# Other slots for the front stages of the first four images and the second pair, other slots for the preparation of w1, and loads of stacks ahead of sendings

## What was changed

Tables of slots replace the shifts. Image 0's `v` moves from slot 7 to 3 and its `get`s one slot earlier; image 1's `tr1` to `kt` move two slots later, its `v` from 9 to 7; the fronts of images 2 and 3 move one to two slots later. Of pair 1 the second and third large dot products, the small ones, sums, gates and scaling move two to four slots later, its last merge stages by none. Pair 2's deeper splits move five slots later. w1 is prepared in slots 31 to 36 instead of 1 to 6. The queue of SyncE issues `get`s ahead of `put`s of the same slot. The first PE work that shares `ps_h` gets the waits that the new place of the sum needs.

```diff
-FRONT_SHIFT = {1: -6, 3: -4}
+OWN = {0: dict(v=3, v_out=4, get_q=4, get_k=5),
+       1: dict(load_h=-5, ln1_stats=-3, ln1_rstd=-2, ln1_norm=0, tr1=3, n1_out=4, qt=5, q_out=6, kt=6, k_out=7, put_q=6, put_k=7,
+               get_q=7, get_k=8, v=7, v_out=8),
+       2: dict(load_h=9, ln1_stats=13, ln1_rstd=14, ln1_norm=15, tr1=16, n1_out=17, qt=18, q_out=19, kt=19, k_out=20, put_q=20,
+               put_k=21, get_q=22, get_k=23, v=24, v_out=25),
+       3: dict(load_h=13, ln1_stats=15, ln1_rstd=16, ln1_norm=18, tr1=20, n1_out=21, qt=22, q_out=23, kt=23, k_out=24, put_q=24,
+               put_k=25, get_q=26, get_k=27, v=28, v_out=29)}
...
-DOT_SHIFT = {1: 3}
+PAIR_OWN = {1: dict(dot0=-9, dot1=-5, dot2=-4, dots_2=0, dots_3=1, sums=2, logits=2, expo=3, gates=3, scale_deep=3, scale_1_0=4,
+                    scale_1_1=4, scale_1_2=4, merge_3=4, merge_2=5, merge_lo=5, merge_hi=6, merge_even=6, merge_odd=6, h_store=7),
+            2: dict(wave_2=-1, wave_3=1)}
...
 W_GROUPS = (dict(max=-20, sum=-17, scale=-10, split=-9, matrices=(0, 3)),
-            dict(max=1, sum=3, scale=3, split=6, matrices=(3, 4)))
+            dict(max=31, sum=34, scale=34, split=35, matrices=(3, 4)))
 W2_SLOT = 8
-FLOOR_SLOT = 5
+FLOOR_SLOT = -8
...
+                        if (i := image_at(slot, f"get_{name}")) is not None:
+                            sp.wait_ge(put_done[t][i % 2], 48 * (i // 2 + 1))
+                            if i >= STACK_BUFS:
+                                sp.wait_ge(S["sb_done"], DUOS * (i - STACK_BUFS + 1))
+                            src = qk_dram[t, i % STACK_BUFS].rearrange("g r j t -> (g r) j t")
+                            sp.dma_start(stack[t][:, i % STACK_BUFS], src).then_inc(got[t][i % 2], 16)
+
+                    for t, name in enumerate("qk"):
                         if (i := image_at(slot, f"put_{name}")) is not None:
...
+                        if slot > W_GROUPS[1]["sum"]:
+                            pe.wait_ge(S["w_scale_in"], 2)
                         attend(i, g)
```

More of the change, by code:

```diff
@@ L50 @@
            relu2=46, relu3=47, down=48, mlp=49, out_add=50, store=51)
-FRONT = ("load_h", "ln1_stats", "ln1_rstd", "ln1_norm", "tr1", "n1_out", "qt", "q_out", "kt", "k_out", "put_q", "put_k",
-         "get_q", "get_k", "v", "v_out")
-FRONT_SHIFT = {1: -6, 3: -4}
+LAST = IMAGES - 1
+OWN = {0: dict(v=3, v_out=4, get_q=4, get_k=5),
[5 more added lines that the diff above has]
+               put_k=25, get_q=26, get_k=27, v=28, v_out=29)}
 TOFF = dict(x_load=-45, wave_cols=-40, wave_rows=-39, wave_2=-38, wave_3=-36, dot0=-28, dot1=-26, dot2=-25, dots_2=-22,
@@ L57 @@
             scale_1_2=-12, merge_3=-14, merge_2=-13, merge_lo=-12, merge_hi=-11, merge_even=-10, merge_odd=-10, h_store=-9)
-DOT_SHIFT = {1: 3}
-LAST = IMAGES - 1
-TAIL = {LAST - 1: dict(ln2_stats=147, ln2_rstd=148, ln2_norm=149, tr2=151, n2_out=152, up0=153, up1=154, up2=155, up3=156,
+PAIR_OWN = {1: dict(dot0=-9, dot1=-5, dot2=-4, dots_2=0, dots_3=1, sums=2, logits=2, expo=3, gates=3, scale_deep=3, scale_1_0=4,
+                    scale_1_1=4, scale_1_2=4, merge_3=4, merge_2=5, merge_lo=5, merge_hi=6, merge_even=6, merge_odd=6, h_store=7),
+            2: dict(wave_2=-1, wave_3=1)}
+OWN.update({LAST - 1: dict(ln2_stats=147, ln2_rstd=148, ln2_norm=149, tr2=151, n2_out=152, up0=153, up1=154, up2=155, up3=156,
                        relu0=154, relu1=155, relu2=156, relu3=157, down=158, mlp=159, out_add=160, store=161),
         LAST: dict(res=153, ln2_stats=154, ln2_rstd=154, ln2_norm=155, tr2=157, n2_out=158, up0=159, up1=160, up2=161, up3=162,
-                   relu0=160, relu1=161, relu2=162, relu3=163, down=163, mlp=164, store=165)}
+                   relu0=160, relu1=161, relu2=162, relu3=163, down=163, mlp=164, store=165)})
 FIRST_SLOT = min(TOFF.values())
-LAST_SLOT = max(TAIL[LAST].values())
+LAST_SLOT = max(OWN[LAST].values())
 W_GROUPS = (dict(max=-20, sum=-17, scale=-10, split=-9, matrices=(0, 3)),
-            dict(max=1, sum=3, scale=3, split=6, matrices=(3, 4)))
+            dict(max=31, sum=34, scale=34, split=35, matrices=(3, 4)))
 W2_SLOT = 8
-FLOOR_SLOT = 5
+FLOOR_SLOT = -8
 CONST_SLOT = -11
@@ L91, in slot_of @@
 def slot_of(name, i):
-    if name in TAIL.get(i, ()):
-        return TAIL[i][name]
-    return 8 * i + OFF[name] + (FRONT_SHIFT.get(i, 0) if name in FRONT else 0)
+    return OWN.get(i, {}).get(name, 8 * i + OFF[name])
 def image_at(slot, name):
@@ L109, in quarter_at, with pair_slot, sums_before @@
     return (i, g) if not rest and 0 <= i < IMAGES else None
+def pair_slot(name, k):
+    return PAIR_OWN.get(k, {}).get(name, TOFF[name] + 16 * k)
 def pair_at(slot, name):
[L113 to L116, removed]
+    return next((k for k in range(PAIRS) if pair_slot(name, k) == slot), None)
+def sums_before(slot):
+    return sum(pair_slot("sums", k) < slot for k in range(PAIRS))
 def issued(slot, name, per=1):
@@ L464, in body @@
                                                      parts[t][:, part]).then_inc(put_done[t][i % 2], 16)
[L466 to L472, removed]
                     if (i := image_at(slot, "load_h")) is not None:
@@ L1018, in body @@
                             pe.wait_ge(S["row_ready"], n)
-                        if (n := sum(TOFF["sums"] + 16 * k < slot for k in range(PAIRS))):
+                        if (n := sums_before(slot)):
                             pe.wait_ge(S["logits_in"], n)
+                        if slot > W_GROUPS[1]["sum"]:
+                            pe.wait_ge(S["w_scale_in"], 2)
                         attend(i, g)
@@ L1041, in body @@
                             pe.wait_ge(S["w_ready"], 1)
-                        if k == 2:
+                        if slot > W_GROUPS[1]["sum"]:
                             pe.wait_ge(S["w_scale_in"], 2)
@@ L1054, in body @@
                                 pe.wait_ge(S["w_ready"], 1)
-                            if (m := sum(TOFF["sums"] + 16 * k < slot for k in range(PAIRS))):
+                            if (m := sums_before(slot)):
                                 pe.wait_ge(S["logits_in"], m)
+                            if (m := issued(slot, "mt")):
+                                pe.wait_ge(S["row_ready"], m)
+                            if quarters:
+                                pe.wait_ge(S["heads_t_ready"], quarters)
                             mm(w_sum_ps, ones[:], w_abs[:], start=True, stop=True).then_inc(S["w_sum_done"], 1)
```

## What the kernel has to compute

```python
# x: 16 images of 256x256
cur = x
for level in range(3):                       # Haar wavelet analysis
    cur, h, v, d = dwt2(cur); details.append((h, v, d))
rec = cur * sigmoid(cur.reshape(B, -1) @ Wa + ba)[:, :, None]
for (h, v, d), (Wd, bd) in zip(reversed(details), det_params):
    w = softmax(stack([h, v, d]).reshape(B, -1) @ Wd + bd)
    rec = idwt2(rec, h * w[:, 0], v * w[:, 1], d * w[:, 2])
h = rec                                      # 16 x 256 tokens x 256 features
# attention in chunks of 64 tokens, each against the chunk before, itself and the next; 16 heads of 16
h = h + window_attention(layernorm(h), Wq, bq, Wk, bk, Wv, bv)
hq, wq, bq = fp8(relu(layernorm(h) @ w1.T + b1)), fp8(w2), f16(b2)
h = h + f16(hq @ wq.T + bq)
```

## The kernel as it stood

| what | value |
|---|---|
| median of three runs | 468.3 us |
| the profiled execution | 469.37 us, span 467.6 us |
| PE busy | 382.1 us (82%) |
| DVE busy | 315.1 us (67%) |
| ACT busy | 292.4 us (63%) |
| POOL busy | 241.1 us (52%) |
| mean granted TensorE clock | 0.942 |
| chain that ended last | PE 55%, issue 19%, DVE 13%, POOL 4% |

### One profiled run, no edit

One profiled execution on the slowest core, in us unless ns is written; L12 is line 12 of the kernel. 1 busy time (PEld: TensorE's weight loads), 2 busy tenths in 40 slices (PEclk: granted clock), 3 DMA queues, 4 the chain that ended last, 5 costly groups with the idle time before them and its releaser, 6 DMA issues.

```text
span 467.6 us, 11300 instructions
## 1 busy us (share of the span) xinstructions
PE 382.1 (82%) x4021; PEld 254.7 (54%) x4021; DVE 315.1 (67%) x750; ACT 292.4 (63%) x580; POOL 241.1 (52%) x502
## 2 busy tenths in 40 slices
PE   0002845786878999999999999999999998988966
PEld 0001522343445676666667676767676665655654
DVE  6897386577767868886997798676767655542131
ACT  1012340434676688778968795888677775878743
POOL 9877486565369528954895483265403112131130
PEclk9999995578697999999999999999999999999999
DMA  8650374157034235452645244525344251000001
GB/s 329 234 156 24 111 208 132 39 173 218 25 116 135 88 119 158 115 167 89 190 113 170 59 126 126 149 58 170 108 121 114 74 147 44 14 25 0 24 25 48
DMA packets 52155, 53.08 MB, mean 114 GB/s; under 512 B 4465, under 2 KB 46065, under 8 KB 51825
## 3 DMA queue, kind: packets, MB, share of 16 engines
q1 hardware_dynamic: 52098, 52.34, 36.7%
HBM read 31.20 MB, written 22.17 MB: 114 GB/s over the span
## 4 chain that ended last, share of the span: by engine, by line
PE 55%; issue 19%; DVE 13%; POOL 4%; DVEq 3%; DMA 2%; ACT 2%; SPq 1%; POOLq 1%; ACTq 0%
PE ps_g L956 26%; PE ps_h L982 7%; PE ps_a L965 5%; PE ps_g L1115 4%; PE ps_t L990 3%; PE ps_b L973 3%; PE ps_g L953 3%; PE ps_g L1077 3%; DVE tops L824 3%; DVE dot_junk L884 2%; POOL rstd L553 1%; POOL w_sb L586 1%; DMA h<-h_dram 1%; DVE stats L871 1%; DVE dot_junk L893 1%
## 5 line engine op out<-in xcount | busy, mean ns | idle before, releaser
L824 DVE TENSOR_REDUCE tops<-ps_a 128x4 f32<-128x768 f32 x128 | 122.2, 955 | 55.6 <-PE ps_a L965 53.1
L647 ACT ACTIVATE probs<-ps_b,exp_scale 128x768 f32<-128x768 f32 x128 | 115.0, 898 | 14.2 <-PE ps_b L973 14.2
L956 PE MATMUL ps_g<-wqkv_sb,w 128*128 128x256 f16 x768 | 95.1, 275 | 1.8 <-DVE wqkv_sb L811 1.8
L956 PEld LDWEIGHTS ps_g<-wqkv_sb,w 128*128 128x128 f16 x768 | 71.9, 99 | 20.7 <-issue 10.8
L636 ACT ACTIVATE wqkv_sb<-ps_g,small_sb,w_scales 128x256 fp8e4<-128x256 f32 x128 | 64.8, 557 | 27.5 <-PE ps_g L956 26.7
L581 POOL TENSOR_TENSOR w_raw<-w_raw,h 128x512 f32<-128x512 f32 x16 | 20.3, 1268 | 106.3 <-DVE w_raw L859 105.8
L956 PE MATMUL ps_g<-n1t,wqkv 128*128 128x256 f16 x384 | 61.9, 305 | 0.0
L965 PE MATMUL ps_a<-stack_k,stack_q 52*128 52x192 f16 x512 | 46.7, 264 | 17.3 <-DVE tops L824 16.7
L982 PE MATMUL ps_h<-probs,vals 128*32 128x192 f32 x1024 | 57.4, 344 | 0.4 <-ACT probs L647 0.4
L973 PE MATMUL ps_b<-stack_q,stack_k 53*128 53x192 f16 x512 | 44.2, 251 | 1.6 <-ACT probs L647 1.6
L956 PEld LDWEIGHTS ps_g<-n1t,wqkv 128*128 128x128 f16 x384 | 35.7, 107 | 15.4 <-issue 3.8
(11 more groups left out here) (151 smaller groups left out, 624.8 us busy)
## 6 DMA issues: line engine op xcount, KB each, us to landing
stack_q<-qk_dram SPq DMA_DIRECT2D x16, 512.0 KB, 3.8
stack_k<-qk_dram SPq DMA_DIRECT2D x16, 512.0 KB, 4.8
qk_dram<-parts_q SPq DMA_DIRECT2D x48, 128.0 KB, 1.9
qk_dram<-parts_k SPq DMA_DIRECT2D x48, 128.0 KB, 1.9
xb<-x SPq DMA_DIRECT2D x8, 512.0 KB, 3.8
h_dram<-merged SPq DMA_DIRECT2D x32, 128.0 KB, 2.6
h<-h_dram SPq DMA_DIRECT2D x32, 128.0 KB, 3.6
out<-w_sb SPq DMA_DIRECT2D x16, 128.0 KB, 1.9
```

The lines of the kernel that those rows point to most:

```text
L647: nc.scalar.activation(probs[:, j % 4], ps_b[:, :, 0:2 * SPAN], ACT.Exp, scale=exp_scale[:, 0:1]).then_inc(S["exp_done"], 1)
L824: V.tensor_reduce(tops[:, i % 2, j::DUOS], ps_a[:, :, 0:2 * SPAN].rearrange("p g (b t) -> p g b t", b=2), AX_X, ALU.max).then_inc(S["max_d ...
L956: last = mm(dst, weights(a, k), tokens(b, k), start=(bias is None and n == 0 and k == 0), stop=(n == len(HI_LO) - 1 and k == 1))
```

## A guess before measuring

PE was taken as full from about 150 us, with DVE and POOL limiting the filling before the first scores. The terms -9 + 3 (w1) + 1.5 (h) gave -4.5 us, so 463.8 us, range 457 to 470.

## On the chip

Run time went up by 0.73%.

The changed kernel takes 471.89 us (median of 20 executions, 465.88 to 474.75), the kernel before 467.69 us (20 executions, 465.0 to 473.98). The ratio is 1.0073, with a 95% interval of 1.0046 to 1.0099: slower by 0.7%. The medians are over all executions, while the ratio leaves out the slow ones, here those over 1.5% above the fastest of their kernel. So the loss is 4.2 us by the medians and about 3.4 us by the ratio.

The account below looks back on a forecast made before the run.

Parts of the forecast that it names:

- The earlier start: First scores start about 9 us earlier: 3 us from image 0's earlier statistics, 6 from image 1's wait for its bank.
- The charge of 1.5 us for h of image 2: Around slot 13: pair 1's later gates on a full POOL may make image 2's statistics wait for h, costing 1.5 us.
- The slots between, put at nothing: Slots 10 to 14, after the first scores: the prediction's sum has no term for a loss there.
- The charge of 3 us for w1: Slots 31 to 36, about 123 to 138 us: w1's late work delays DVE's reductions for PE's scores, costing 3 us.
- The way to the other side: DVE stands still before image 2 for all 9 us, w1 costs 6.5 us: near 474 us; slower by over 1%: 0.14.
- The clock: Rerun's theory, at 65 to 80 and 131 to 136 us: 5 to 9 us more at half clock; no chance given.

## Review

### Why the prediction was wrong

The prediction was 463.8 us in a range of 457 to 470, from -9 us for an earlier start, +1.5 us for h of image 2 and +3 us for w1. Measured were 471.89 us against 467.69: slower by 4.2 us, or by about 3.4 us by the ratio of 1.0073, and outside the range. Beside a later series of the kernel before the changed kernel was 5.1 us slower (470.79 against 465.71).

**The main cause of the loss is the late preparation of w1.** The kernel before with this move alone takes 470.75 us against 465.71, 5.0 us more. The changed kernel with w1 put back takes 466.65 us instead of 470.79, 4.1 us less. All the other new slots together bring about nothing, where 7.5 us of gain were forecast; of the miss that is the larger part.

**The earlier start: right.** The prediction had the first scores 9 us earlier, since the statistics of image 0 go ahead of dot products and the value product of image 1 no longer waits for its bank. In the one traced execution of each kernel they start at 61.74 us instead of 72.93, 11.2 us earlier. One reason was overrated: with the split of w1 back in the start they still come at 61.50 us, so the new slots of the other stages suffice for it.

**The charge of 1.5 us for h of image 2: this step failed.** The prediction saw that pair 1's gates come later and that GpSimd has no room, and still priced the wait at 1.5 us. (The gates come three slots later and not four, as it said; the sums and logits come four later, and the small dot products of that pair five and six.) DVE waits 6.46 us for h, with its queue closed to the reductions that PE needs, and PE's scores of slot 15 start at 80.25 us after 7.35 us of nothing. The lead over the kernel before fell there from 8.2 to 1.3 us, 6.9 us in one slot (7.2 us in a second trace of the same kernel). The start of attention had been moved by 11 us, but the merge of pair 1 only by 0.6 us (stored from 65.16 instead of 65.74 us). The prediction also left out SyncE's queue: the load of k's stack of image 1 waited for its own sending, whose last piece was 4.05 us under way, and the load of h stood behind it, so h was asked for at 73.87 us, 3.1 us later than before. With h asked for first DVE waited 3.03 us, and the kernel took 467.91 us instead of 470.79.

**The slots between, put at nothing: a smaller miss.** From slot 10 to 14 the lead fell from 11.2 to 8.2 us. Small dot products of pair 2 stand in DVE's queue there. In the kernel before the three of 128x192 took 1.28 us and the three of 128x48 took 0.60 us; started earlier, beside GpSimd's merge and the longer of its wavelet steps, they took 2.64 and 1.72 us, which is 2.5 of the 3.0 us.

At slot 15 9.9 of the 11.2 us were gone. Later slots gave some of it back: at slot 36 the lead was 5.1 us. That lead belongs to two single executions. By the medians all new slots without the move of w1 give 466.65 us against 465.71, a ratio of 1.0020 (0.9991 to 1.0049), so nothing of the 9 us is left at the end. The charge for h and the slots around it should have been about 9 us; this figure is that difference, and only the 6.9 and 3.0 us were seen in a trace.

**The charge of 3 us for w1: right mechanism, too small.** The prediction counted DVE's 2.27 + 3.25 us and about 1 us of scale steps against DVE's free time in the stretch, 6.2 of 15 us, and charged half of it. But free time of an engine whose queue is in order is not a place where a long instruction fits. The split is a serial piece over two engines: ScalarE's half takes 2.01 us, DVE waits for it 1.17 us and then takes 2.35 us, and the reduction for PE's next scores stands behind. PE stands still for 5.00 us, against 1.34 us at that place in the kernel before and with w1 prepared early. From slot 36 to 37 this is 6.1 us instead of 2.4, 3.7 us more. The maximum makes a second hole, of 2.44 us in the trace of the kernel with w1 alone moved; from slot 31 to 33 the kernels with the late maximum take 5.3 us, the others 3.4 to 4.8, so it cost 0.5 to 1.9 us there. With only the split moved the kernel loses 2.6 us in all (468.89 against 466.33), as part of the 3.7 us is paid back at the start.

With the two corrected terms the sum is -9 + 9 + 4 to 5, or +4 to +5 us, against 3.4 to 5.1 us measured. It agrees partly by its making, as both corrections are differences of measured times.

**The way to the other side** that the prediction named was this one: DVE standing still before image 2 for the whole gain, and w1 costing its 6.5 us in full. Its place and its mechanism were right. Its price was too high: by its own terms it comes to 474.8 us (474 was written), and w1 cost 4 to 5 us and not 6.5.

**The clock.** Another theory was that typical executions lose their time to the half clock of TensorE (1.2 GHz), while the traced one was spared. It does not explain the loss: the changed kernel and the one with w1 put back differ by 4.1 us at median granted clocks of 0.942 and 0.944. It does go in part with the scatter within one kernel: four executions of the changed kernel at 0.950 took 465.88 to 469.60 us, five at 0.931 took 471.14 to 473.36, but five at 0.942 spread from 469.06 to 474.75. Which of the two is the cause there stays open, since no execution at 0.931 was traced. The clock falls to half after the hole (0.50 from 135 to 140 us), but it is also 0.50 from 140 to 145 us in the kernel before, and from slot 37 to 48 the kernels with the late split need 30.6 to 31.7 us, the kernel before 31.6. So in the traces the price of the split is the hole itself, and not slower products behind it.

### What to carry to other kernels

When work that is needed late is moved out of a crowded start, ask what it will stand in front of: a long instruction in the in-order queue that feeds the bottleneck can cost about its length, whatever room the engine's mean load leaves. Here a DVE instruction of 2.35 us with 1.17 us of waiting ahead of it cost 3.7 us, one of 2.28 us cost 0.5 to 1.9. An earlier start is worth what the next input allows: follow the next tile back to its producer and through the queue that asks for it before counting the gain. And take the size of an effect from many executions: here the one traced execution of the slower kernel (465.88 us) was 3.5 us faster than that of the faster kernel (469.37 us). Two traces can still be compared from slot to slot, once it is known where they run alike.

### What the runs showed of the hardware

The same DVE instruction, the low half of w1 over 128x2048, took 3.25 us early (in the kernel before, from 64.56 us) and 2.35 us late (in the changed kernel, from 132.41 us). When the early one began, GpSimd was still at two adds of pair 1's merge, until 65.66 us. Beside it another GpSimd add over 128x512 took 2.81 us (from 65.90 us); in the trace of the changed kernel, with w1 gone from there, the same add took 1.16 us. It ended at 68.71 us, 0.9 us after the DVE instruction had ended at 67.81. The dot products that DVE ran beside GpSimd in the changed kernel show the other direction, three of one form with 0.35, 1.11 and 1.18 us:

```profile
64.18 1.11 DVE L904 CUSTOM_DVE_ANT_0 dot_junk<-det,wtok_sb 128x192 f32<-128x192 f32 x1
65.23 0.08 DVE L904 DVE_READ_ACCUMULATOR2_ANT dots<- 128x1 f32 x1
65.23 0.35 DVE L904 CUSTOM_DVE_ANT_0 dot_junk<-det,wtok_sb 128x192 f32<-128x192 f32 x1
65.51 0.08 DVE L904 DVE_READ_ACCUMULATOR2_ANT dots<- 128x1 f32 x1
65.51 1.18 DVE L904 CUSTOM_DVE_ANT_0 dot_junk<-det,wtok_sb 128x192 f32<-128x192 f32 x1
```

The slow one from 65.51 us falls beside a GpSimd add that ran from 65.32 for 1.16 us, and ended 0.2 us after it; the one from 64.18 us falls beside the merge, which ended at 65.08 us, and ended 0.2 us after that. The Trainium skill, page "SBUF — State Buffer", section "SBUF: two separate sides", calls the port pair that VectorE and GpSimd share an exclusive lock and not a bandwidth split, held for the whole instruction; among others it binds a VectorE instruction with two inputs in SBUF against a GpSimd instruction that reads SBUF. These rows agree: the dots and the add each end a short while (0.2 and 0.9 us) after the instruction that they fell beside. In its late place, where GpSimd was nearly idle (two instructions, of 0.20 and 0.80 us), the DVE instruction was 0.9 us shorter, which did not pay for where it was put.

Sends of k to DRAM took a median of 1.9 us over the program, but the one issued at 69.42 us, right behind the four stores of h, took 4.05 us, and SyncE's queue stood still for 3.5 us until it had landed (from 69.97 to 73.49 us). The median of a group hides such a one.
